# Maxima of twelve key tiles without mask products in two buffers, and V2's products dealt out among K2's and K3's

### What is the reference?

```python
q, k, v = (split_heads(bitlinear(x, w)) for w in (w_q, w_k, w_v))   # w ternary per group of 128
q, k = apply_rope(q), apply_rope(k)
scores = einsum('bhqd,bhkd->bhqk', q, k) * HEAD_DIM ** -0.5
scores = where(causal, -inf, scores)          # causal: key later than query
probs = softmax(scores)
x = layernorm(x + bitlinear(merge(probs @ v), w_o))
x = layernorm(x + ffn(x))                     # silu(x Wg) * (x Wu), then Wd
```

### What was edited?

The units of the first twelve key tiles have no mask products. Tile j writes its running maximum into buffer j % 2 and reads the one of tile j-1 from the other, so an unmasked strip of tile j stands in one buffer only. In V3 the hidden value is added to these strips (VectorE for head groups 0 and 1, GpSimd for 2 and 3, two instructions each of 768 elements per partition), and a maximum of both buffers joins them (four instructions of 768 elements on VectorE). The last four tiles keep their masks. V2's four products are dealt out among the eight of K2 and K3, with other counts of units beside each product; the first transpose of maxima comes a quarter of a product later. Places that follow from the order move with it: the split of the last token block into high and low parts, the wait ahead of the first key loads. The program also sets the size of a scratch buffer of the DMA (dynamic_dma_scratch_size) to 1024.

```diff
--- before.py
+++ after.py
@@ -51,8 +51,11 @@
 
 
 
-PRODUCTS = [(kind, b, i) for kind, b in (("v", 0), ("v", 1), ("k", 0), ("q", 0), ("k", 1), ("v", 2), ("k", 2), ("k", 3),
-                                         ("v", 3)) for i in range(4)]
+PRODUCTS = [(kind, b, i) for kind, b in (("v", 0), ("v", 1), ("k", 0), ("q", 0), ("k", 1)) for i in range(4)]
+PRODUCTS += [("v", 2, 0), ("k", 2, 0), ("k", 2, 1), ("v", 2, 1), ("k", 2, 2), ("k", 2, 3), ("v", 2, 2), ("k", 3, 0), ("k", 3, 1),
+             ("v", 2, 3), ("k", 3, 2), ("k", 3, 3)]
+PRODUCTS += [("v", 3, i) for i in range(4)]
+assert len(set(PRODUCTS)) == len(PRODUCTS)
 assert TB == G == 4
 NUMBER = {product: r for r, product in enumerate(PRODUCTS)}
 
@@ -69,8 +72,12 @@
 NM = len(MAXIMA)
 FIRST_TILE = [m for m, (j, _) in enumerate(MAXIMA) if j == 0]
 
-BESIDE = {(kind, b, i): n for kind, b, n in (("v", 2, 4), ("k", 2, 4), ("k", 3, 2)) for i in range(4)}
+BESIDE = {(kind, b, i): n for kind, b, counts in (("v", 2, (5, 5, 5, 4)), ("k", 2, (3, 3, 3, 3)), ("k", 3, (3, 3, 2, 1)))
+          for i, n in enumerate(counts)}
 BESIDE["v", 3, 1] = 8
+
+OPEN = 3 * TB
+STRIPS = OPEN * STRIP
 
 RAW = {TURN["k", b, i]: (b - 2) * G + i for b in (2, 3) for i in range(G)}
 FIRST_RAW = min(RAW)
@@ -141,6 +148,8 @@
         rotated = sb("rotated", [P, 3, BLK], F32)
         neg_max = sb("neg_max", [P, 2, QT, P], F32R)
         head_rows, tail_column = sb("head_rows", [P, HG], F32), sb("tail_column", [P, 1], F32)
+        run_odd = sb("run_odd", [P, G, HG, TQ], F32)
+        run, hidden_value = (run_max, run_odd), sb("hidden_value", [P, STRIP], F32)
         hidden_t = sb("hidden_t", [P, STRIP], F32)
 
 
@@ -173,6 +182,8 @@
         max_begun = sem("max_begun")
         max_ready, max_taken, max_turned = sem("max_ready"), sem("max_taken"), sem("max_turned")
         neg_done = sem("neg_done")
+        odd_begun, hidden_value_set, hidden_by_dve, hidden_by_pool, merged = (
+            sem("odd_begun"), sem("hidden_value_set"), sem("hidden_by_dve"), sem("hidden_by_pool"), sem("merged"))
 
         spans = maxima_beside()
         swap = [r ^ HG for r in range(HD)]
@@ -210,21 +221,36 @@
             at_least(eng, max_begun, begun)
             at_least(eng, max_taken, count - begun)
 
-        def unit_view(m, shift=0):
+        def written(j):
+
+            return j % 2 if j < OPEN else 0
+
+        def unit_view(m):
 
             j, gs = MAXIMA[m]
             w = width(j)
             if len(gs) == 2:
                 made = max(w, 64)
                 here = ps[:, slot(m):slot(m) + 2, 0:HG * made].rearrange("p a (n w) -> p a n w", w=made)[:, :, :, made - w:]
-                return here, run_max[:, gs[0]:gs[0] + 2, :, TQ - w:]
-            there = run_max[:, gs[0], :, TQ - w:].rearrange("p (a n) w -> p a n w", n=2)
+                return (here, *(part[:, gs[0]:gs[0] + 2, :, TQ - w:] for part in (run[written(j)], run[written(j - 1)])))
+            theres = [part[:, gs[0], :, TQ - w:].rearrange("p (a n) w -> p a n w", n=2)
+                      for part in (run[written(j)], run[written(j - 1)])]
             if w >= P:
                 here = ps[:, slot(m):slot(m) + 2, 0:2 * w].rearrange("p a (n w) -> p a n w", w=w)
             else:
                 made = max(w, 64)
                 here = ps[:, slot(m), 0:HG * made].rearrange("p (a n w) -> p a n w", n=2, w=made)[:, :, :, made - w:]
-            return here, there
+            return (here, *theres)
+
+        def hide_strips(eng, ops, a, done):
+
+            wait_taken(eng, UNIT[OPEN - 1, 2 * a + 1] + 1)
+            eng.wait_ge(hidden_value_set, 1)
+            for side in range(2):
+                strips = run[side][:, 2 * a:2 * a + 2, :, 0:STRIPS].rearrange("p g h (i s q) -> p (g h) i s q", s=2,
+                                                                             q=STRIP)[:, :, :, side, :]
+                ops.tensor_tensor(strips, strips, hidden_value[:].unsqueeze(1).unsqueeze(1)
+                                  .to_broadcast([P, 2 * HG, OPEN // 2, STRIP]), ALU.add).then_inc(done, 1)
 
         def sync(sp):
             def load_w(n):
@@ -309,7 +335,7 @@
             sp.dma_start(x_raw[:], w_t[G - 1]).then_inc(wo_loaded, 16)
 
             sp.wait_ge(tail_stored, 16)
-            sp.wait_ge(prod_ready, NUMBER["k", 2, G - 1] + 1)
+            sp.wait_ge(prod_ready, max(NUMBER[kind, 2, G - 1] for kind in "vk") + 1)
             sp.wait_ge(hi_stored[0], 32 * 3)
             sp.wait_ge(lo_stored[0], 16 * 3)
             load_keys(sp, 0, parts, k_slots, k_loaded)
@@ -379,6 +405,7 @@
                                     pattern=[[-1, P]], channel_multiplier=1).then_inc(consts, 1)
 
             nc.gpsimd.memset(neg_max[:].bitcast(F32), 0.0).then_inc(rows_zeroed, 1)
+            nc.gpsimd.memset(run_odd[:, :, :, 0:STRIP].rearrange("p g h q -> p (g h) q"), LOWEST).then_inc(odd_begun, 1)
             pool.wait_ge(consts, 2)
             nc.gpsimd.tensor_copy(ident16[:], ident[:]).then_inc(consts, 1)
             for n in range(NW):
@@ -397,8 +424,9 @@
                 if pending is not None:
                     low(pending)
                 pending = u
-                if product in (("v", 2, 2), ("v", 2, 3)):
-                    low_tokens(4, range(2 * product[2] - 4, 2 * product[2] - 2))
+                if product in (("v", 2, 1), ("v", 2, 2)):
+                    low_tokens(4, range(2 * product[2] - 2, 2 * product[2]))
+            hide_strips(pool, nc.gpsimd, 1, hidden_by_pool)
 
         def tensor(pe):
             def mean_magnitudes(n):
@@ -469,9 +497,9 @@
                 tos = [ps[:, slot(m) + n, 0:heads * made] for n in range(2)]
                 for n, to in enumerate(tos):
                     g, h = (gs[0], n * heads) if len(gs) == 1 else (gs[n], 0)
-                    nc.tensor.matmul(to, k_hi[:, (b % 2) * G + g, (j % TB) * P:(j % TB + 1) * P],
-                                     q_diag[:, h:h + heads, g, TQ - made:], start=True, stop=False)
-                for to in tos:
+                    last = nc.tensor.matmul(to, k_hi[:, (b % 2) * G + g, (j % TB) * P:(j % TB + 1) * P],
+                                            q_diag[:, h:h + heads, g, TQ - made:], start=True, stop=j < OPEN)
+                for to in tos if j >= OPEN else ():
 
                     strip = to.rearrange("p (h w) -> p h w", w=made)[:, :, made - w:made - w + STRIP]
                     last = nc.tensor.matmul(strip, ident16[:], mask[:, 0:heads, :], start=False, stop=True)
@@ -481,6 +509,7 @@
                 m = NM + g
 
                 wait_taken(pe, NM)
+                pe.wait_ge(merged, g + 1)
                 at_least(pe, max_placed, g - 1)
                 for h in range(HG):
                     for t in range(QT):
@@ -498,7 +527,7 @@
                 last.then_inc(max_back, 1)
 
 
-            BEHIND = {(2, 0): (turn_maxima, 0), (2, 1): (turn_maxima, 1), (2, 3): (turn_back, 0), (3, 0): (turn_back, 1),
+            BEHIND = {(2, 1): (turn_maxima, 0), (2, 2): (turn_maxima, 1), (2, 3): (turn_back, 0), (3, 0): (turn_back, 1),
                       (3, 1): (turn_maxima, 2), (3, 2): (turn_maxima, 3), (3, 3): (turn_back, 2)}
 
             pe.wait_ge(consts, 1)
@@ -579,7 +608,7 @@
 
             def begin_maxima(m):
 
-                here, there = unit_view(m)
+                here, there, _ = unit_view(m)
                 act.wait_ge(max_ready, m + 1)
                 act.wait_ge(sin_done, TURN["q", 0, G - 1] + 1)
                 act.wait_ge(tail_stored, 16)
@@ -632,10 +661,10 @@
             for product in PRODUCTS[2 * TB:]:
                 kind, b, i = product
                 u = TURN.get(product)
+                for m in spans[product]:
+                    if m in FIRST_TILE:
+                        begin_maxima(m)
                 if kind == "v":
-                    for m in spans[product]:
-                        if m in FIRST_TILE:
-                            begin_maxima(m)
                     copy_values(b, i)
                 if product in (("k", 1, 1), ("k", 1, 2)):
                     place_queries(range(2 * i - 2, 2 * i))
@@ -646,8 +675,8 @@
                 pending = u
                 if product in (("q", 0, 0), ("q", 0, 1)):
                     high_tokens(3, range(2 * i, 2 * i + 2))
-                if product in (("v", 2, 2), ("v", 2, 3)):
-                    high_tokens(4, range(2 * i - 4, 2 * i - 2))
+                if product in (("v", 2, 1), ("v", 2, 2)):
+                    high_tokens(4, range(2 * i - 2, 2 * i))
                 if product == ("v", 3, 2):
                     place_maxima(0)
                     place_maxima(1)
@@ -705,13 +734,20 @@
 
             def take_max(m):
                 j, gs = MAXIMA[m]
-                here, there = unit_view(m)
+                here, there, before = unit_view(m)
                 if m in FIRST_TILE:
                     return
                 dve.wait_ge(max_ready, m + 1)
 
                 wait_taken(dve, UNIT[j - 1, gs[-1]] + 1)
```

(20 more changed lines are left out.)

### Where does the old version spend its time?

The page is one execution under the profiler, slowest core; times in us unless marked ns, Lnnn a source line. Parts: engine busy times, 40 slices in busy tenths (PEclk is TensorE's granted clock), DMA queues, the critical chain, the costliest instruction groups (busy, mean ns, idle before and its releaser), DMA issues.

```text
span 280.0 us, 5492 instructions; the slowest of 8 cores (276.7 to 280.0 us)
## 1 busy us (share of the span) xinstructions
PE 264.8 (95%) x2077; PEld 211.6 (76%) x2077; DVE 198.3 (71%) x311; ACT 134.2 (48%) x237; POOL 122.0 (44%) x114
## 2 busy tenths in 40 slices
PE   8598899999999999999999999999999989999990
PEld 7365677897867777777787777878778779999980
DVE  1494578886995889888539999889799475631145
ACT  1566875126753402233235758666675537333320
POOL 2324948499980446799700233040221014532311
PEclk9999999999999999999999999999999999999998
DMA  5993379958369982448999999999940000000001
GB/s 51 316 282 103 113 232 277 376 229 310 157 176 301 295 200 80 185 153 218 341 257 332 316 306 322 342 342 339 333 173 2 1 0 4 0 2 0 0 2 75
DMA packets 17578, 52.81 MB, mean 189 GB/s; under 512 B 1968, under 2 KB 2480, under 8 KB 15280
## 3 DMA queue, kind: packets, MB, share of 16 engines
q1 hardware_dynamic: 17552, 52.46, 60.3%
HBM read 33.58 MB, written 18.87 MB: 187 GB/s over the span
## 4 chain that ended last, share of the span: by engine, by line
PE 76%; DMA 10%; issue 4%; POOL 4%; DVE 3%; ACT 1%; POOLq 0%; SPq 0%
PE ps L429 30%; PE ps L1175 11%; PE ps L1031 10%; PE ps L472 6%; DMA wk_hi<-parts 6%; PE ps L1077 5%; PE ps L1187 5%; DMA x_raw<-x_t 4%; PE ps L1131 2%; POOL xt_lo L339 2%; POOL v_all L330 2%; PE ps L409 2%; PE ps L488 1%; PE ps L477 1%; PE ps L1108 1%
## 5 line engine op out<-in xcount | busy, mean ns | idle before, releaser
L714 DVE TENSOR_TENSOR pj_run_max<-ps,pj_run_max 128x896 f32<-128x896 f32 (+11 forms) x44 | 38.9, 884 | 11.5 <-PE ps L477 9.5
L1282 ACT ACTIVATE at_probs<-ps 128x1024 f32<-128x1024 f32 (+7 forms) x64 | 37.1, 621 | 20.3 <-PE ps L1037 19.1
L1345 DVE TENSOR_TENSOR at_acc<-at_probs,at_acc 128x896 f32<-128x896 f32 (+13 forms) x52 | 43.7, 841 | 3.7
L429 PE MATMUL ps<-wv_hi,xt_hi 128*128 128x512 f32 x64 | 29.4, 460 | 1.5 <-DVE wv_lo L668 1.1
L429 PE MATMUL ps<-xt_hi,wk_hi 128*128 128x512 f32 x64 | 27.5, 430 | 0.7 <-issue 0.7
L358 POOL TENSOR_TENSOR pj_rotated<-pj_rotated,pj_turned 128x512 f32<-128x512 f32 (+1 forms) x20 | 24.8, 1239 | 7.5 <-DVE pj_turned L703 7.1
L578 ACT ACTIVATE pj_k_hi<-pj_rotated 128x512 fp32r<-128x512 f32 x16 | 10.1, 630 | 34.5 <-POOL pj_rotated L358 34.5
L964 POOL TENSOR_TENSOR at_w_abs<-at_w_abs,at_w_sign 128x512 f32<-128x512 f32 x4 | 5.6, 1397 | 47.9 <-DVE at_w_abs L1352 47.9
L429 PE MATMUL ps<-wv_lo,xt_hi 128*128 128x512 f32 x64 | 25.2, 393 | 0.0
L429 PE MATMUL ps<-xt_hi,wk_lo 128*128 128x512 f32 x64 | 25.1, 392 | 0.0
L429 PE MATMUL ps<-wv_hi,xt_lo 128*128 128x512 f32 x64 | 25.0, 391 | 0.0
(11 more groups left out here) (174 smaller groups left out, 602.7 us busy)
## 6 DMA issues: line engine op xcount, KB each, us to landing
parts<-pj_k_hi SPq DMA_DIRECT2D x32, 256.0 KB, 5.2
xt_hi<-parts SPq DMA_DIRECT2D x5, 1024.0 KB, 14.0
xt_lo<-parts SPq DMA_DIRECT2D x5, 1024.0 KB, 15.5
parts<-pj_run_max SPq DMA_DIRECT2D x1, 4096.0 KB, 19.3
parts<-pj_k_lo SPq DMA_DIRECT2D x16, 256.0 KB, 5.9
v_all<-w_t SPq DMA_DIRECT2D x12, 256.0 KB, 8.2
x_raw<-x_t SPq DMA_DIRECT2D x6, 512.0 KB, 8.8
wk_lo<-parts SPq DMA_DIRECT2D x3, 1024.0 KB, 15.5
```

What stands on the lines that cost most here:

```text
L429: last = nc.tensor.matmul(to, lhs, rhs, start=(k == 0 and n == 0), stop=(k == KC - 1 and n == 2))
L714: nc.vector.tensor_tensor(there, here, there, ALU.max).then_inc(max_taken, 1)
L1282: nc.scalar.activation(to, here[:, :, :, seen(e)], ACT.Exp, scale=SCALE).then_inc(exp_done, 1)
L1345: nc.vector.tensor_tensor(a, p, a, ALU.add).then_inc(added, 1)
```

### How fast was the old version?

| | before |
|---|---|
| time, median of 3 runs | 279.98 us (279.70 to 280.33) |
| profiled execution, its own time | 281.9 us |
| its span on the slowest core | 280.0 us (cores 276.7 to 280.0) |
| TensorE (PE) busy | 264.8 us, 95% |
| VectorE (DVE) busy | 198.3 us, 71% |
| ScalarE (ACT) busy | 134.2 us, 48% |
| GpSimd (POOL) busy | 122.0 us, 44% |
| granted TensorE clock, slowest core | 0.997 |

### What was predicted before the run?

TensorE, busy 54.00 of 54.00 us, bounded the V2, K2, K3 stretch; without masks VectorE's 46.09 us would. Stretch 50.5 us, 3.5 saved, less 1.3 given back in V3: net 2.2, 279.98 to 277.8 us, range 275.4 to 280.2.

### Faster or slower?

The edit cost 2.1% of the run time.

| | before | after |
|---|---|---|
| time, median | 279.97 us (279.70 to 280.33) | 286.31 us (285.27 to 286.64) |
| ratio, with its 95% interval | | 1.0212 (1.0191 to 1.0233) |
| profiled execution, its own time | 281.9 us | 286.06 us |
| its span on the slowest core | 280.0 us | 284.0 us |
| V2's first product to V3's first, median of the cores | 54.15 us (54.13 to 54.17) | 55.52 us (54.15 to 55.72) |

The change makes the kernel 6.3 us slower. Both are read from the starts of the products (twelve matmuls each) in the timeline of every core. By the medians of the cores the stretch lost 1.4 us where a gain was forecast, V3 lost 4.3 us, and what lies behind is unchanged. Core by core both together lost 3.9 to 6.1 us, and the time of the kernel is that of its slowest core.

A forecast was written before the change was run, and what follows sets the result against it.

The forecast's parts named there:

- The masks' worth: V2, K2, K3 stretch: removed mask products cost 0.19 us a unit, 7.6 us for forty, leaving TensorE 46.4 us.
- an ideal unit: Two matmuls of 448 columns at 2.4 GHz plus one 0.23 us product step, 0.60 us against 0.79 measured.
- VectorE as the new limit: V2, K2, K3 stretch: VectorE keeps 46.09 us and TensorE waits for it; stretch put at 50.5 us, 3.5 saved.
- the last maximum: End of the stretch: the last unit's maximum, about 0.8 us, falls behind VectorE's 46.09 us.
- The low half of the last token block: Right before K3's first product, on a busy GpSimd: perhaps 1 us of wait.
- The join in V3: V3: VectorE's additions bring about 1.0 us to TensorE, merges push the transposes some 0.3 us; 1.3 us given back.
- The price of an instruction: V3: each addition or merge of 768 elements on VectorE about 0.96 us, by the maximum of that size.
- GpSimd's own two additions: V3: they come while nothing waits long for them; no cost given.
- Keys arriving too late: Attention: later first key loads on a 102% busy DMA make it wait, VectorE's extra 5.7 us exposed; 281.5 us.
- The other half of this case: V3, within the late-keys case of 281.5 us: VectorE's extra 5.7 us is exposed.
- A saving in the stretch reaches the end: Behind the stretch TensorE runs with hardly a gap, so savings come out at the end unless something takes them back.

### Why was the prediction wrong?

The prediction said 277.8 us, 2.2 us faster; the kernel took 286.3 us, 6.3 us slower. It gave 13% to slower. Below, the stretch is the products V2, K2 and K3 with 40 of the 48 units beside them; V3 with the last eight units and the join follows it.

The main cause of the outcome: what the removed mask products gave back in the stretch was eaten by the way the products and units were dealt out, and the join of the two buffers (four additions of the hidden value and four merges) came on top in V3. With the order of before and everything else of the change kept, the kernel took 279.65 us, 0.42% under the kernel before, so the dealing costs 7.1 us; with the join alone left out it took 282.5 us, so the join costs 4.1 us. The step of the prediction that failed is the stretch: it took the dealing out for a help and forecast 50.5 us, and it was 55.5 us. Point by point:

- **The masks' worth, forecast 0.19 us a unit and 7.6 us for 40: too large.** The mechanism was right. The estimate subtracted an ideal unit without any cost of passing from unit to product, and part of that cost stays without the masks. The timelines show 0.79 us before and 0.63 us after for the same unit, and in the dealt order K2's products with three units took 0.44 to 0.47 us less without masks than with them, 0.15 us a unit: about 6.2 us for 40. In the order of before, 5.2 us of it arrived (stretch 54.15 to 48.91 us). TensorE's work in the stretch was therefore not 46.4 us but 48.4 to 48.7 us, by its busy time in the two kernels where it hardly waits.
- **VectorE as the new limit, with the dealing keeping both engines fed, forecast 50.5 us: the step that failed.** The step set VectorE's total (46.1 us) against TensorE's (46.4 us) and let one pace the other. In the order of before the limit stayed TensorE: the stretch ran in 48.91 us with TensorE busy 48.74 of 48.94 us. As dealt it took 55.5 us, because the loads alternate: beside V2's second product with its five units VectorE is full (6.03 of 6.23 us, TensorE 5.26), as it also rotates the K product just made, and beside K2's products with three units it idles (2.1 and 1.0 us in the first two pairs of them). The prediction named the five units and gave them no term of their own: of the 4.4 us between VectorE's 46.1 and its 50.5 it explained 0.8 us by the last maximum and perhaps 1 us by the low half. With 3 units beside V2's products and 3 or 4 beside K's, in the same order of products and on top of the earlier low half, the stretch went from 51.6 to 48.5 us and the time down by 3.8 us.
- **The low half of the last token block, forecast "perhaps 1 us": mis-sized.** It was named rightly. TensorE waited 2.04 us, and on five of eight cores the clock was then at half for over 3 us, which made K3's first two products 11.3 to 11.6 us instead of 10.0. Making all of the low half beside V2's second product, in place of half of it beside the third, brought 3.4 us of time.
- **The join in V3, forecast 1.3 us given back: mis-sized by three times.** V3 grew by 3.9 us on the cores whose clock stayed up and by 4.3 to 4.7 us on the other five. The price of an instruction was taken as 0.96 us, from a maximum of the same size. That maximum reads one of its operands from PSUM, and such maxima took the same time whether GpSimd worked or not: one of 704 elements 0.89 us either way, over all cores of the kernel before. The additions and merges read both operands from SBUF. Merges with GpSimd idle did take 0.95 us each, but beside GpSimd's work the additions took 1.77 and 2.02 us and the slowest merge 2.07 us. VectorE had only 0.80 us of idle at the place, and the rest became TensorE's waits, 2.29 us at a unit and 0.98 us at the first transpose. GpSimd's own two additions, which the prediction took as free since nothing waits long for them, are what the slowest merge ran beside. Moving VectorE's additions behind the maxima turned the first wait into a longer second one (3.87 us; the kernel took 288.2 us), so what counts is the amount of VectorE's work ahead of the transposes. How much of the 4.1 us would be left with GpSimd idle was not tried.
- **Keys arriving too late, the strongest way to slower, priced at 281.5 us: did not happen.** From the first matmul of the attention to the end every core took 130.7 to 130.8 us after and 130.7 to 131.6 us before, and no wait of TensorE names a key load. V2's last product is the tenth of the twelve, not the ninth, and that did no harm either. The other half of this case, the join exposed, came true for 4.1 of its 5.7 us. Its price does not add up: 279.97 - 3.5 + 5.7 is 282.2 us even without any wait for keys.
- **A saving in the stretch reaches the end: right.** What lies behind V3 was 130.7 to 130.9 us on every core of every changed kernel.

The Trainium skill, "SBUF — State Buffer", section "Terms", states that VectorE and GpSimd arbitrate for a pair of SBUF ports which one of them holds alone for a full instruction. The trace agrees: the merge of 768 elements took 0.95 us with GpSimd idle and 2.07 us where it started while GpSimd's addition was running. In the kernels with the join, all 40 merges that started during an addition of GpSimd ended 0.81 to 0.82 us after the end of that addition, however early in it they had started.

The two parts do not add up: alone they gave -1.2 and +3.7 us, together +6.3 us. Beside V2's first three products and K3's first, where TensorE waits for VectorE or GpSimd, the saved mask products only lengthened its waits (these four take within 0.12 us of the same time with and without masks). The size of the DMA scratch buffer was not tried by itself; the kernel with the dealing out alone, which has the old size, took the same 130.7 to 130.9 us behind V3.

### What carries over to other kernels?

Compare engines product by product and not by totals: with about 48 us of work for TensorE and 45 us for VectorE, the stretch finished in 48.5 us when each piece was balanced and in 51.6 us when the limit alternated between them. Two PSUM slots stood between the engines here; more were not tried. When work is reordered, find for each consumer the last producer that now stands just ahead of it; here a block of 2.5 us on GpSimd that used to have four products between itself and its reader came right before it and cost 3.4 us. Postponed work that must be done before a barrier (the join before the transposes) is paid at the price it has there, beside whatever other engine works on the same memory, against the idle time that the engine has there. Take that price from an instruction whose operands lie in the same memories, not only from one of the same size.

### What did the runs show of the hardware?

- One wait of about 2.0 us of TensorE was followed on five cores by a fall of the granted clock from 1.00 to 0.50, that is from 2.4 to 1.2 GHz (from 113 to 116 us on the slowest core), and on the other three, with the same wait, by none. It added 1.3 to 1.6 us to the wait. With that wait gone the clock stayed at 1.00 in the stretch on every core. The Trainium skill, "TensorE: Matmul & The Clock Gate", section "Part 1: The HAM clock gate", gives these two rates for a busy and an idle TensorE; the trace agrees, with matmuls of 512 columns starting 0.43 us apart against 0.23 us.
- In V3 the same was seen after the wait of 2.3 us of the change (five of eight cores) and after 3.87 us of waiting where VectorE's additions stood behind the maxima (seven of eight, 0.93 for V3 on the slowest core). In the order of before, with the join, waits of 0.7 and 1.1 us were followed by a fall on two cores and by none on six.
- VectorE's addition of two SBUF operands of 768 float32 elements varied from 1.31 to 2.57 us over these kernels, always with GpSimd at work on SBUF as well. The merge of the same size took 0.95 us with GpSimd idle. Where it started while GpSimd's addition was running it took 1.14 to 2.59 us and always ended 0.81 to 0.82 us after that addition (142.01 + 1.83 = 143.84 us on the slowest core of the change, the merge from 142.59 to 144.66 us). Maxima with one operand in PSUM kept their time: 0.89 us for 704 elements with GpSimd busy or idle.
